# An attention and expert-routing kernel on eight cores: a copy moved to GpSimd, the first tile's similarities from centred rows, and new orders on every engine

## The chip, the cores and the metric

The kernel runs on the 8 cores of one Trainium2 chip. Each core has five engines with in-order queues: TensorE (PE; its weight loads are shown as PEld), VectorE (DVE), ScalarE (ACT), GpSimd (POOL) and SyncE (SP), the last only issuing DMAs here. They meet through semaphores. The time is the device time in microseconds of the slowest core, and the median of several executions is compared. All cores do the same work on different batches, and nothing passes between them.

## The reference

There are 16 batches of 256 rows with 128 columns, and a context of 64 rows for each batch. First comes cross-attention with 16 heads of size 8, then a layer of 1024 experts that are chosen per row by keys:

```python
x = x + attention(layernorm(x), ctx, W_Q, W_K, W_V, W_O)      # 16 heads, softmax over 64 keys
z = layernorm(x)
n = z * rsqrt(mean(z * z) + eps) * norm_w
q = (n @ wq)                                  # 8 heads, 2 sides, 128
sim = einsum(q, keys)                         # per head: 32 numbers on either side
s1, i1 = top_k(sim[0], 16);  s2, i2 = top_k(sim[1], 16)
score = s1[:, None] + s2[None, :]             # 256 sums; the 16 best are kept
hidden = gelu(n . expert_down[index]) * relu(score)
x = x + sum(hidden * expert_up[index])
```

## The kernel before, in words

Each core has two batches of 256 rows, in 4 tiles of 128 rows: tiles 0 and 1 are batch 0, tiles 2 and 3 batch 1. The weights `wq` and the keys are folded into one matrix `sim_w` of 128x512 (`fold_keys`, `turn_folded`), so that one product (`similarities`) gives a tile's similarities: 8 heads, 2 sides, 32 numbers.

Attention of a tile: VectorE takes mean and variance (`norm_in`), GpSimd the inverse root (`inverse_root(0, t)`), VectorE scales (`scale_in`), TensorE turns and projects (`turn_y`, `project_q`), scores in two halves (`score`), VectorE subtracts the peak (`find_peak`, `shift_scores`), TensorE turns the scores (`turn_scores`), ScalarE takes exponentials (`exps`), TensorE attends (`attend`), VectorE divides (`divide`), TensorE turns and projects again (`turn_attn`, `add_x`, `project_out`).

Routing of a tile: `norm_attended` (mean and variance), `inverse_root(1, t)`, `scale_attended` (writes `xn`), `turn_norm`, `copy_norm` (writes `xnT`), `similarities`. ScalarE copies the similarities twice out of PSUM: whole (`copy_sims`) and rounded to the type fp32r (`copy_high`). GpSimd subtracts the one from the other (`split`), and TensorE turns high and low parts together (`turn_sims`, copied by `copy_simsT`). VectorE sorts the eight largest of each side (`sort`, for four heads at a time), GpSimd makes a list of candidate sums (`pair_cands`), and VectorE finds the 16th best (`find_best`, the cut; four heads each).

Per tile and head, 32 times in all: `pair` makes all 1024 sums in two PSUM banks by a product of `simsT` with the 0/1 matrix `spread`; ScalarE's `find_below` makes a mask of those under the cut (128x1024); TensorE's `lower` adds a huge negative number where the mask is set, in the same banks; then either VectorE adds what is above zero to the tile's sum (`add_kept`, 24 heads) or ScalarE writes it to a place of its own (`keep`, 8 heads), which GpSimd adds for tiles 2 and 3 (`add_more`). In the end of a tile: `turn_kept`, `gate` (times the gelu of `hidden`), `mix` with `expert_up`, `finish` (adds x), and a DMA out.

Four slots of two PSUM banks hold `pair` and `lower`; a slot is free again when its `add_kept` or `keep` is done. Nothing schedules at run time: the order on each engine is written out by hand as a list of calls, the bank of each product stands in a table (`PLACES`), and `KEEP_WARM` says before which products TensorE multiplies zeros (`claim`, line 306). `warm_up` does eight such products at the start. The code for tiles in `RAW_TILES` and `HIGH_ON_POOL` stands in the kernel before, with both tuples empty.

Of the kernel before, what the change touches and what calls it, by code (L numbers as in the profile page):

```python
# [1047 lines left out]
```

How the kernel before makes its waits and increments, by code:

```python
            def claim(*name):  # L298
                b, n = PLACES[name], WIDTH.get(name[0], 1)
                for of, count in sorted({of for of in held_by[b:b + n] if of is not None}):
                    pe.wait_ge(drained[of], count)
                drains[b] += 1
                held_by[b:b + n] = [(b, drains[b])] * n
                for k in range(KEEP_WARM.get(name, 0)):
                    pe.matmul(bank(b), zeros[:], zeros[:].unsqueeze(1).to_broadcast([P, BANK // P, P]), start=True, stop=True)
                return bank(b, n)
# [7 lines left out]
            def was_read(*name):  # L315
                p = products[name]
                pe.wait_ge(p.done, p.drains)
# [1 line left out]
            def warm_up():  # L320
                pe.wait_ge(zeros_ready, 1)
                for n in range(WARM_UPS):
                    pe.matmul(bank(WARM_BANK), zeros[:], zeros[:].unsqueeze(1).to_broadcast([P, BANK // P, P]), start=True, stop=True)
# [1 line left out]
            def fold_keys(part):  # L325
                if part == 0:
                    claim("folded")
                    pe.wait_ge(routing_loaded, 32)
                for n in range(SETS):
                    h, side = divmod(SETS * part + n, 2)
                    mm = pe.matmul(bank(PLACES["folded",])[n * NK:(n + 1) * NK, part * D:(part + 1) * D],
                                   keysT[:, h, side, :], wqT[:, 2 * h + side, :], start=True, stop=True)
                if part == SETS - 1:
                    give(mm, "folded")
```

## Time and profile before

| | us |
|---|---|
| median of 3 runs (lowest to highest) | 96.72 (96.41 to 97.05) |
| the profiled execution | 97.01 |
| its span, slowest core (all cores 94.5 to 95.2) | 95.2 |
| busy: PE, DVE, ACT, POOL | 88.0, 78.1, 67.2, 44.7 |
| 32 masks on ACT (`find_below`, line 674) | 34.4 |
| 24 `add_kept` on DVE (line 961) | 29.1 |
| 64 products of `pair`, 64 of `lower` (lines 476, 486) | 23.2, 19.0 |
| 24 keep-warm products (line 306) | 8.7 |

The span is from the first to the last instruction of the slowest core; the profiled execution's own time is 1.8 us longer. Busy times of matmuls overlap, so that 24 keep-warm products with 8.7 us of busy time take less than that from their neighbours. A mean duration is not the distance from one instruction to the next: distances are read from start times, or from the chain of waits, which counts each microsecond once.

### The profile page before, as it was taken

Reading aid. Unit: us, or ns where it says so; the run is one execution under the profiler, and the core shown is the slowest. Engines: PE = TensorE matmul, PEld = TensorE weight load, DVE = VectorE, ACT = ScalarE, POOL = GpSimd, SP = SyncE. Lnnn points to the kernel's source line nnn. Section 1 sums busy time; section 2 is a strip of 40 time slices with the busy share of each in tenths; the row PEclk is TensorE's granted clock in tenths of the full one; section 3 lists DMA queues with packets and bytes.
Section 4 is the critical chain, followed back from the end, with each engine's and each line's share of the span. In section 5 each row is a group of like instructions: output and inputs, shape, how many; then the busy total and the mean of one; then the engine's idle time right before and its main releaser. Section 6 shows DMA issues by size and latency. Waiting matters only on the chain.

```text
span 95.2 us, 1926 instructions; the slowest of 8 cores (94.5 to 95.2 us)
## 1 busy us (share of the span) xinstructions
PE 88.0 (92%) x572; PEld 59.9 (63%) x572; DVE 78.1 (82%) x300; ACT 67.2 (71%) x100; POOL 44.7 (47%) x116
## 2 busy tenths in 40 slices
PE   5959999999999999999999996989889899999990
PEld 2234587878999535469877865732434357769990
DVE  0069999959958999999899999699998786999941
ACT  5004422765799998889489999999999999872000
POOL 1026850101889020258988898899706309000000
PEclk9999999999999999999999999999999999999999
DMA  0978988100000000000000000000000000000010
GB/s 13 250 138 265 315 318 208 43 0 0 3 7 0 0 0 0 3 3 0 7 0 3 3 25 0 0 0 0 7 0 0 3 0 0 0 0 0 28 34 28
DMA packets 2026, 4.06 MB, mean 43 GB/s; under 512 B 224, under 2 KB 1376, under 8 KB 1888
## 3 DMA queue, kind: packets, MB, share of 16 engines
q1 hardware_dynamic: 1728, 3.28, 12.3%
q0 software_dynamic: 144, 0.52, 2.2%
q10 hardware_dynamic: 144, 0.13, 0.7%
q8 instruction: 5, 0.08, 0.4%
q14 instruction: 5, 0.04, 0.2%
HBM read 3.67 MB, written 0.26 MB: 41 GB/s over the span
## 4 chain that ended last, share of the span: by engine, by line
PE 51%; DVE 15%; POOL 11%; ACT 9%; issue 7%; DMA 4%; POOLq 0%; DVEq 0%; ACTq 0%
DVE probsT L961 9%; PE psum L505 8%; PE psum L486 8%; PE psum L476 8%; ACT below L674 6%; DMA x_in<-in_x 4%; PE psum L306 4%; PE psum L466 4%; PE psum L495 3%; PE psum L376 3%; PE psum L400 3%; POOL sims_hl L748 2%; PE psum L439 2%; POOL cands L777 2%; PE psum L386 2%
## 5 line engine op out<-in xcount | busy, mean ns | idle before, releaser
L674 ACT ACTIVATE below<-psum,best 128x1024 bf16<-128x1024 f32 x32 | 34.4, 1128 | 1.8 <-PE psum L476 1.6
L961 DVE SCALAR_TENSOR_TENSOR probsT<-psum,probsT 128x1024 f32<-128x1024 f32 x24 | 29.1, 1218 | 2.6 <-PE psum L486 1.6
L476 PE MATMUL psum<-spread,simsT 128*128 128x512 f32 x64 | 23.2, 453 | 1.2 <-DVE probsT L961 1.1
L486 PE MATMUL psum<-below,below_ident 128*128 128x512 bf16 x64 | 19.0, 383 | 0.6 <-ACT below L674 0.6
L476 PEld LDWEIGHTS psum<-spread,simsT 128*128 128x128 f32 x64 | 10.6, 189 | 7.1 <-DVE probsT L961 5.1
L731 POOL TENSOR_TENSOR rstd<-var_eps,neg_half 128x1 f32<-128x1 f32 x8 | 4.4, 552 | 10.0 <-DVE var_eps L818 9.5
L486 PEld LDWEIGHTS psum<-below,below_ident 128*128 128x128 bf16 x64 | 4.4, 99 | 7.1 <-ACT below L674 4.2
L306 PE MATMUL psum<-zeros 128*128 128x512 bf16 x24 | 8.7, 388 | 0.1
L505 PEld LDWEIGHTS psum<-up,geluT 128*128 128x128 f32 x64 | 7.9, 192 | 1.0 <-issue 0.5
L400 PEld LDWEIGHTS psum<-v_blocks,probsT 128*128 128x128 f32 x64 | 7.9, 191 | 0.9 <-issue 0.5
L466 PEld LDWEIGHTS psum<-xnT,downT 128*128 128x128 f32 x64 | 7.8, 192 | 0.5
L505 PE MATMUL psum<-up,geluT 128*128 128x128 f32 x64 | 8.1, 276 | 0.0
L748 POOL TENSOR_TENSOR sims_hl<-sims,sims_hl 128x512 fp32r<-128x512 f32 x4 | 5.1, 1272 | 6.3 <-ACT sims_hl L659 6.3
L466 PE MATMUL psum<-xnT,downT 128*128 128x128 f32 x64 | 8.0, 276 | 0.0
L400 PE MATMUL psum<-v_blocks,probsT 128*128 128x18 f32 x64 | 8.0, 258 | 0.0
L926 DVE MATCH_REPLACE8 cands_rest<-best,cands 128x87 f32<-128x87 f32 x32 | 7.1, 235 | 0.0
L904 DVE MAX8 sorted<-sims 128x8 f32<-128x32 f32 x64 | 6.7, 178 | 0.0
L790 POOL TENSOR_TENSOR probsT<-probsT,kept_even 128x1024 f32<-128x1024 f32 x2 | 4.8, 2378 | 3.9 <-ACT kept_even L681 3.8
L790 POOL TENSOR_TENSOR probsT<-probsT,scores 128x1024 f32<-128x1024 f32 x2 | 4.8, 2382 | 3.9 <-ACT scores L681 3.9
L877 DVE TENSOR_REDUCE peak<-psum 128x8 f32<-128x512 f32 x8 | 5.3, 684 | 1.2 <-PE psum L376 1.1
L607 ACT ACTIVATE probsT<-psum 128x512 f32<-128x512 f32 x8 | 4.7, 599 | 2.3 <-PE psum L386 2.3
L923 DVE MAX8 best<-cands 128x8 f32<-128x38 f32 x32 | 4.0, 186 | 2.3 <-POOL cands L781 2.3
(89 smaller groups left out, 156.2 us busy)
## 6 DMA issues: line engine op xcount, KB each, us to landing
wqT<-in_wqT SPq DMA_DIRECT2D x1, 1024.0 KB, 9.8
downT<-in_downT SPq DMA_DIRECT2D x1, 512.0 KB, 10.5
up<-in_up SPq DMA_DIRECT2D x1, 512.0 KB, 11.3
spread<-in_spread POOLq DMA_DIRECT2D x1, 512.0 KB, 5.6
x_in<-in_x SPq DMA_DIRECT2D x2, 128.0 KB, 4.3
keysT<-in_keysT SPq DMA_DIRECT2D x1, 256.0 KB, 6.6
out<-y_out SPq DMA_DIRECT2D x4, 64.0 KB, 1.6
for_kv<-in_for_kv SPq DMA_DIRECT2D x1, 195.5 KB, 4.1
```

What stands on the lines that cost most here:

```text
L306: pe.matmul(bank(b), zeros[:], zeros[:].unsqueeze(1).to_broadcast([P, BANK // P, P]), start=True, stop=True)
L400: mm = pe.matmul(ps[:, c * w:(c + 1) * w], probsT[:, t, s, n * P:(n + 1) * P], v_blocks[:, t // BATCH_TILES, c, :, :].rearrange("p a d -> ...
L466: mm = pe.matmul(ps[:, n * P:(n + 1) * P], downT[:, c * P:(c + 1) * P], xnT[:, t, :], start=True, stop=True)
L476: mm = pe.matmul(ps[:, s * BANK:(s + 1) * BANK], simsT[:, t, h, :], spread[:, s * BANK:(s + 1) * BANK], start=True, stop=h in DIRECT[t], s ...
L486: mm = pe.matmul(bank(b + s), below_ident[:], below[:, b // 2, s * BANK:(s + 1) * BANK], start=False, stop=True, skip_group_check=True)
L505: mm = pe.matmul(bank(PLACES["out", t])[:, 0:D], geluT[:, t, s, n * P:(n + 1) * P], up[:, HALF_CHUNKS * s + n, :], start=(s == 0 and n == ...
L674: nc.scalar.activation(below[:, p.bank // 2, :], p.ps[:], ACT.Relu, scale=-1.0, bias=best[:, t, h, TOP - 1:TOP]).then_inc(below_ready[p.ba ...
L748: nc.gpsimd.tensor_tensor(sims_hl[:, t, :, 1, :], sims[:, t].rearrange("p h s k -> p h (s k)"), sims_hl[:, t, :, 0, :].bitcast(F32), ALU.s ...
L790: nc.gpsimd.tensor_tensor(kept(t), kept(t), kept_more(t, n), ALU.add).then_inc(kept_summed[t], 1)
L904: k = step(nc.vector.max(sorted8[:, t, h, s, :], sims[:, t, h, s, :]))
L926: reached[t, h] = step(nc.vector.match_replace(cands_rest[:, h, :], best[:, t, h, 0:MAX8], cands[:, t, h, EDGE:CANDS], 0.0))
L961: ins = nc.vector.scalar_tensor_tensor(kept(t), p.ps[:], 0.0, kept(t), ALU.max, ALU.add)
```

## The change

Two edits and a new set of orders.

1. `HIGH_ON_POOL` holds all tiles. ScalarE's `copy_high` is gone; GpSimd's `pool_high` makes the rounded copy out of the `sims` in SBUF, after `copy_sims`, and then `split` runs as before.
2. `RAW_TILES` holds tile 0. For it VectorE writes `xn` as x minus its mean (`centre`), without the root. `similarities(0)` is made from that, and `copy_sims(0)` multiplies each row by the root. The experts' `hidden` needs the scaled rows: VectorE scales `xn` to `x_scaled` (`scale_attended(0)`), TensorE turns it on its own (`turn_scaled`), ScalarE copies (`copy_scaled`). `sort(0, *)` compares the copy in SBUF and not the PSUM bank.
3. `EPS_ON_DVE` also holds (1, 1): that eps is added on VectorE. The keep-warm products are 11 instead of 24.
4. All orders and bank numbers are new. Before, attention went through the tiles as 0, 2, 1, 3; now it goes 0, 1, 2, 3. The experts' heads of tile 1 start earlier, and tile 2 is finished before tile 1. Which heads ScalarE and VectorE take (`ACT_HEADS`) is unchanged.

```diff
-DVE_LAST = (7, 2, 6, 6)
-OUT_ORDER = (0, 1, 2, 3)
+DVE_LAST = (5, 7, 6, 7)
+OUT_ORDER = (0, 2, 1, 3)
-HIGH_ON_POOL = ()
-EPS_ON_DVE = ((0, 0), (1, 0))
-RAW_TILES, HALF_SIMS = (), ()
+HIGH_ON_POOL = (0, 1, 2, 3)
+EPS_ON_DVE = ((0, 0), (1, 0), (1, 1))
+RAW_TILES, HALF_SIMS = (0,), ()
 KEEP_WARM = {
-    ('attnT', 1): 1, ('hidden', 2, 0): 1, ('k', 0): 1, ('k', 1): 1, ('kept', 1, 1): 1, ('norm', 1): 1,
-    ('norm', 3): 1, ('pairs', 0, 6): 1, ('pairs', 1, 2): 1, ('pairs', 1, 4): 2, ('pairs', 1, 6): 1,
-    ('pairs', 2, 2): 1, ('pairs', 2, 4): 1, ('pairs', 2, 5): 1, ('probs', 0, 0): 1, ('q', 0): 2, ('simsT', 1, 0): 1,
-    ('simsT', 1, 1): 1, ('simsT', 3, 0): 2, ('y', 2): 2,
+    ('hidden', 2, 1): 1, ('pairs', 0, 1): 2, ('pairs', 3, 5): 1, ('probs', 0, 0): 2, ('proj', 2): 1,
+    ('scaled', 0): 2, ('simsT', 2, 0): 1, ('v', 0): 1,
 }
+PLACES.update({("scaled", *at): b for at, b in {
+    (0,): 4}.items()})
...
         @block.tensor
-            warm_up(); project_k(0); project_k(1); turn_y(0); project_q(0); project_v(0); score(0); turn_y(2)
+            warm_up(); project_k(1); turn_y(0); project_k(0); project_q(0); project_v(1); score(0); turn_y(1)
...
+            turn_scores(0, 1); fold_keys(0); fold_keys(1); fold_keys(2); attend(0, 1); turn_scores(1, 0); score(2)
+            turn_scores(1, 1); turn_attn(0); attend(1, 0); fold_keys(3); turn_y(3); attend(1, 1); project_q(3)
+            add_x(0); project_out(0); turn_folded(); turn_attn(1); score(3); add_x(1); turn_norm(0); project_out(1)
+            turn_scores(2, 0); similarities(0); turn_scores(2, 1); attend(2, 0); turn_norm(1); turn_scores(3, 1)
...
         @block.gpsimd
-            add_bias(2); inverse_root(0, 3); load_spread(); inverse_root(1, 0); split(0); pair_cands(0, 0)
-            pair_cands(0, 1); add_bias(3); inverse_root(1, 2); inverse_root(1, 1); split(2); pair_cands(2, 0)
+            add_bias(2); inverse_root(0, 3); add_bias(0); inverse_root(1, 0); inverse_root(1, 1); pool_high(0)
+            split(0); pair_cands(0, 0); pool_high(1); pair_cands(1, 0); split(1); inverse_root(1, 2); pair_cands(0, 1)
+            pool_high(2); split(2); pair_cands(2, 0); pair_cands(2, 1); add_bias(3); pair_cands(1, 1)
+            inverse_root(1, 3); add_more(2, 1); pool_high(3); split(3); pair_cands(3, 0); add_more(2, 2)
...
         @block.vector
+            norm_attended(0); centre(0); find_peak(3, 1); norm_attended(1); scale_attended(0); shift_scores(3, 1)
+            find_peak(3, 0); scale_attended(1); shift_scores(3, 0); sort(0, 0); sort(0, 1); sort(1, 0); divide(2)
+            find_best(0, 0); sort(1, 1); norm_attended(2); find_best(1, 0); scale_attended(2); divide(3)
+            add_kept(0, 2); add_kept(0, 1); find_best(0, 1); add_kept(0, 3); sort(2, 0); sort(2, 1); add_kept(0, 4)
+            add_kept(0, 7); add_kept(1, 2); find_best(2, 0); add_kept(0, 6); add_kept(0, 5); norm_attended(3)
+            find_best(2, 1); scale_attended(3); gate(0, 1); gate(0, 0); find_best(1, 1); sort(3, 0); finish(0)
...
+            finish(2); add_kept(1, 6); add_kept(1, 4); add_kept(3, 2); add_kept(1, 7); add_kept(3, 3); add_kept(3, 4)
+            add_kept(3, 6); gate(1, 0); add_kept(3, 7); gate(1, 1); gate(3, 0); gate(3, 1); finish(1); finish(3)
```

The order of instructions on GpSimd, first as it was, behind `pair_cands(0,0)`: the nine rows of `pair_cands(0,1)`, then the bias of tile 3 and the root of tile 2.

```order
L757 TENSOR_SCALAR margin<-top_sim 128x4
L759 TENSOR_TENSOR lists_low<-sorted8,margin 128x64
L766 TENSOR_TENSOR cands<-sims,lists_low 128x4x32
L767 TENSOR_TENSOR cands<-sims,lists_low 128x4x32
L768 TENSOR_TENSOR cands<-sorted8,lists_low 128x4x7
L770 TENSOR_TENSOR cands<-sorted8,lists_low 128x4x8
L777 TENSOR_TENSOR cands<-sorted8,lists_low 128x4x7
L777 TENSOR_TENSOR cands<-sorted8,lists_low 128x4x8 x2
L781 TENSOR_TENSOR cands<-cands,not_top 128x4x32
L737 TENSOR_TENSOR x_bias<-x_in,for_out 128x128
L728 TENSOR_SCALAR var_eps<-mean_var 128x1
L731 TENSOR_TENSOR rstd<-var_eps,neg_half 128x1
```

Now, in the same place. First comes the cast of tile 1 (`pool_high`, line 742), then the nine rows of `pair_cands(1,0)`, the split of tile 1 (line 748) and the eps of tile 2; `pair_cands(0,1)` comes only behind the root that follows.

```order
L742 CAST sims_hl<-sims 128x8x64
L757 TENSOR_SCALAR margin<-top_sim 128x4
L759 TENSOR_TENSOR lists_low<-sorted8,margin 128x64
L766 TENSOR_TENSOR cands<-sims,lists_low 128x4x32
L767 TENSOR_TENSOR cands<-sims,lists_low 128x4x32
L768 TENSOR_TENSOR cands<-sorted8,lists_low 128x4x7
L770 TENSOR_TENSOR cands<-sorted8,lists_low 128x4x8
L777 TENSOR_TENSOR cands<-sorted8,lists_low 128x4x7
L777 TENSOR_TENSOR cands<-sorted8,lists_low 128x4x8 x2
L781 TENSOR_TENSOR cands<-cands,not_top 128x4x32
L748 TENSOR_TENSOR sims_hl<-sims,sims_hl 128x8x64
L728 TENSOR_SCALAR var_eps<-mean_var 128x1
```

What moved: a cast, a whole pairing, a split and a root now stand between the two pairings of tile 0.

On TensorE, the end of the program before: lines 495 are the transposes of the kept sums (four are one `turn_kept`), lines 505 the mixes (four are one `mix`), 476 and 486 `pair` and `lower`.

```order
L495 MATMUL psum<-for_q,probsT 128x128 x4
L476 MATMUL psum<-spread,simsT 128x512 x2
L495 MATMUL psum<-for_q,probsT 128x128 x4
L486 MATMUL psum<-below,below_ident 128x512 x2
L476 MATMUL psum<-spread,simsT 128x512 x2
L486 MATMUL psum<-below,below_ident 128x512 x2
L505 MATMUL psum<-up,geluT 128x128 x4
L495 MATMUL psum<-for_q,probsT 128x128 x4
L486 MATMUL psum<-below,below_ident 128x512 x2
L505 MATMUL psum<-up,geluT 128x128 x8
L495 MATMUL psum<-for_q,probsT 128x128 x8
L505 MATMUL psum<-up,geluT 128x128 x12
```

Now:

```order
L486 MATMUL psum<-below,below_ident 128x512 x4
L476 MATMUL psum<-spread,simsT 128x512 x2
L486 MATMUL psum<-below,below_ident 128x512 x2
L476 MATMUL psum<-spread,simsT 128x512 x2
L486 MATMUL psum<-below,below_ident 128x512 x2
L495 MATMUL psum<-for_q,probsT 128x128 x4
L486 MATMUL psum<-below,below_ident 128x512 x2
L495 MATMUL psum<-for_q,probsT 128x128 x4
L505 MATMUL psum<-up,geluT 128x128 x4
L495 MATMUL psum<-for_q,probsT 128x128 x8
L505 MATMUL psum<-up,geluT 128x128 x12
```

What moved: the transposes and mixes of tile 2 have gone out of this end to places before `pair(3, 5)` and among the pairs behind it; behind the last `lower` (line 486) of before stood two mixes, two transposes' worth of tile 3 and three mixes, and now stand one transpose and one mix of tile 1 and then the same two transposes and three mixes.

On VectorE, around the first cut (lines 923 to 930 of before, 924 to 931 of the change). Before, behind the first half's sort of tile 0:

```order
L890 RECIPROCAL rsum<-psum 128x16
L892 TENSOR_TENSOR attn<-psum,rsum 128x128
L904 MAX sorted8<-sims 128x8 x8
L911 TENSOR_TENSOR not_top<-psum,sorted8 128x128
L915 TENSOR_REDUCE top_sim<-sorted8 128x4
L923 MAX best<-cands 128x8 x4
L926 MATCH_REPLACE cands_rest<-best,cands 128x87 x4
L930 MAX best<-cands_rest 128x8 x4
L890 RECIPROCAL rsum<-psum 128x16
L892 TENSOR_TENSOR attn<-psum,rsum 128x128
L923 MAX best<-cands 128x8 x4
L926 MATCH_REPLACE cands_rest<-best,cands 128x87 x4
```

Now, from the same sort's last row on:

```order
L916 TENSOR_REDUCE top_sim<-sorted8 128x4
L905 MAX sorted8<-sims 128x8 x8
L912 TENSOR_TENSOR not_top<-sims,sorted8 128x128
L916 TENSOR_REDUCE top_sim<-sorted8 128x4
L905 MAX sorted8<-sims 128x8 x8
L912 TENSOR_TENSOR not_top<-psum,sorted8 128x128
L916 TENSOR_REDUCE top_sim<-sorted8 128x4
L891 RECIPROCAL rsum<-psum 128x16
L893 TENSOR_TENSOR attn<-psum,rsum 128x128
L924 MAX best<-cands 128x8 x4
L927 MATCH_REPLACE cands_rest<-best,cands 128x87 x4
L931 MAX best<-cands_rest 128x8 x4
```

What moved: `sort(1, 0)` and, out of sight above these rows, `divide(1)`, `norm_attended(1)` and `scale_attended(1)` stand before the first cut instead of behind it; the comparison of line 912 reads `sims` for tile 0.

## Rows read from the trace of the kernel before

**Rows 1.** The page, section 1: busy us, share of span, instructions.
```profile
PE 88.0 (92%) x572; PEld 59.9 (63%) x572; DVE 78.1 (82%) x300; ACT 67.2 (71%) x100; POOL 44.7 (47%) x116
```

**Rows 2.** Table by stretches: length, PE, PEld, DVE, ACT, POOL busy, granted clock, DMA.
```profile
22.00:30.00 8.00, 8.00 (x71) 7.70 (x70) 6.79 (x43) 6.98 (x14) 6.05 (x20) 1.00 0.01 3
29.64:89.05 59.41, 56.69 (x318) 36.52 (x317) 54.56 (x216) 52.48 (x68) 32.64 (x78) 1.00 0.01 2
75.00:89.05 14.05, 13.65 (x82) 9.52 (x81) 12.88 (x14) 10.17 (x11) 2.37 (x1) 1.00 0.00 1
```

**Rows 3.** Timeline of VectorE and TensorE at the end: start us, length us.
```profile
87.83 1.22 DVE L961 SCALAR_TENSOR_TENSOR probsT<-psum,probsT 128x1024 f32<-128x1024 f32 x1
...
89.20 1.06 PE L495 MATMUL psum<-for_q,probsT 128*128 128x128 f32 x8
90.10 2.84 PE L505 MATMUL psum<-up,geluT 128*128 128x128 f32 x24
```

**Rows 4.** Timeline, tile 0 from its similarities to its first cut.
```profile
22.23 0.60 ACT L637 ACTIVATE sims<-psum 128x512 f32<-128x512 f32 x1 [1.33 <-PE psum L439]
...
23.46 1.27 POOL L748 TENSOR_TENSOR sims_hl<-sims,sims_hl 128x512 fp32r<-128x512 f32 x1 [4.27 <-ACT sims_hl L659]
...
27.19 0.44 POOL L781 TENSOR_TENSOR cands<-cands,not_top 128x128 f32<-128x128 f32 x1
...
28.95 0.69 DVE L930 MAX8 best<-cands_rest 128x8 f32<-128x87 f32 x4
```

**Rows 5.** Chain of waits, 9 to 22 us: start us, us on the chain, what.
```profile
9.13 0.54 PE psum L306 x2
...
16.77 0.11 PE psum L409
...
17.49 0.30 PE psum L420 x2
...
18.67 0.44 PE psum L386 x4
...
19.41 0.84 PE psum L400 x8
...
21.14 1.07 PE psum L439 x2
```

**Rows 6.** VectorE's waits from 29.64 to 89.05: us in total, times, longest.
```profile
DVE probsT L961 <- PE psum L486: 1.6, 2, 0.8
DVE best L923 <- POOL cands L781: 1.4, 3, 0.7
```

**Rows 7.** Groups by line and shape on GpSimd: count, busy us, mean ns.
```profile
L748 POOL TENSOR_TENSOR sims_hl<-sims,sims_hl 128x512 fp32r<-128x512 f32 x4 | 5.1, 1272 | 6.3 <-ACT sims_hl L659 6.3
...
L715 POOL COPY v_blocks<-for_kv 128x16 f32<-128x16 f32 x2 | 0.3, 206 | 0.0
```

**Rows 8.** The same view, VectorE's groups of `scale_attended`, `norm_attended` and `divide`.
```profile
L823 DVE TENSOR_SCALAR xn<-psum,mean_var,rstd 128x128 f32<-128x128 f32 x4 | 1.6, 399 | 0.0
...
L814 DVE BATCH_NORM_AGGREGATE mean_var<-stats 128x2 f32<-128x6 f32 x8 | 1.5, 182 | 0.3
...
L892 DVE TENSOR_TENSOR attn<-psum,rsum 128x128 f32<-128x128 f32 x4 | 1.2, 291 | 0.1
L812 DVE BATCH_NORM_STATS2 stats<-psum 128x6 f32<-128x128 f32 x4 | 1.2, 288 | 0.1
...
L890 DVE RECIPROCAL rsum<-psum 128x16 f32<-128x16 f32 x4 | 1.0, 242 | 0.1
```

**Rows 9.** Timeline of VectorE, two sorts of tile 1 in a row.
```profile
49.26 0.83 DVE L904 MAX8 sorted<-sims 128x8 f32<-128x32 f32 x8
...
50.48 0.84 DVE L904 MAX8 sorted<-sims 128x8 f32<-128x32 f32 x8
```

**Rows 10.** Timeline of ScalarE, five masks back to back.
```profile
62.21 5.13 ACT L674 ACTIVATE below<-psum,best 128x1024 bf16<-128x1024 f32 x5
```

**Rows 11.** Timeline of TensorE, the eight warm-ups.
```profile
0.98 3.60 PE L323 MATMUL psum<-zeros 128*128 128x512 bf16 x8 [0.98 <-POOL zeros L792]
```

More of the change, by code:

```diff
@@ L511, in _ @@
             masks = [0] * SLOTS
-            warm_up(); project_k(0); project_k(1); turn_y(0); project_q(0); project_v(0); score(0); turn_y(2)
-            project_v(1); project_q(2); turn_scores(0, 0); score(2); turn_y(1); attend(0, 0); project_q(1)
-            turn_scores(0, 1); fold_keys(0); fold_keys(1); fold_keys(2); attend(0, 1); score(1); add_x(0)
-            turn_attn(0); fold_keys(3); turn_y(3); project_out(0); turn_scores(2, 0); turn_folded(); turn_scores(2, 1)
-            project_q(3); attend(2, 0); turn_norm(0); score(3); similarities(0); attend(2, 1); turn_scores(1, 0)
@@ L518, in _ @@
-            turn_scores(3, 0); turn_scores(1, 1); attend(1, 0); turn_sims(0, 1); turn_sims(0, 0); turn_scores(3, 1)
-            attend(1, 1); hidden(0, 0); pair(0, 0); turn_attn(2); add_x(2); attend(3, 0); pair(0, 3); attend(3, 1)
-            lower(0, 0); project_out(2); pair(0, 6); lower(0, 3); pair(0, 4); turn_attn(1); lower(0, 6); pair(0, 2)
-            lower(0, 4); pair(0, 1); add_x(1); project_out(1); lower(0, 2); turn_norm(2); pair(0, 5); lower(0, 1)
-            similarities(2); turn_attn(3); lower(0, 5); turn_norm(1); pair(0, 7); add_x(3); similarities(1)
@@ new lines, in _ @@
+            add_x(0); project_out(0); turn_folded(); turn_attn(1); score(3); add_x(1); turn_norm(0); project_out(1)
+            turn_scores(2, 0); similarities(0); turn_scores(2, 1); attend(2, 0); turn_norm(1); turn_scores(3, 1)
+            turn_scores(3, 0); similarities(1); turn_sims(0, 0); turn_sims(0, 1); attend(2, 1); pair(0, 0); pair(0, 2)
+            hidden(1, 0); turn_attn(2); attend(3, 0); add_x(2); project_out(2); attend(3, 1); lower(0, 0); pair(0, 1)
+            lower(0, 2); turn_scaled(0); turn_sims(1, 0); lower(0, 1); turn_norm(2); pair(0, 3); hidden(0, 1)
@@ new lines, in _ @@
+            pair(1, 0); similarities(2); lower(0, 3); pair(0, 4); lower(1, 0); hidden(2, 1); pair(0, 7); lower(0, 4)
+            pair(1, 2); lower(0, 7); turn_sims(2, 0); lower(1, 2); pair(0, 6); pair(0, 5); turn_attn(3)
+            turn_sims(1, 1); hidden(0, 0); lower(0, 6); turn_sims(2, 1); pair(2, 1); lower(0, 5); pair(2, 0); add_x(3)
+            project_out(3); lower(2, 1); hidden(1, 1); lower(2, 0); turn_kept(0, 0); turn_kept(0, 1); pair(2, 5)
+            turn_norm(3); pair(1, 1); similarities(3); mix(0, 0); pair(1, 3); mix(0, 1); lower(2, 5); lower(1, 1)
@@ L535, in product @@
+            lower(3, 3); pair(3, 6); lower(3, 4); pair(3, 7); lower(3, 6); turn_kept(1, 0); lower(3, 7)
+            turn_kept(1, 1); mix(1, 0); turn_kept(3, 0); turn_kept(3, 1); mix(1, 1); mix(3, 0); mix(3, 1)
         def product(engine, *name):
@@ new lines, in _ @@
+            exps(1, 0); exps(1, 1); copy_attn(0); copy_y(3); copy_folded(); copy_q(3); copy_attn(1); copy_sim_w()
+            copy_norm(0); exps(2, 0); copy_sims(0); exps(2, 1); copy_norm(1); copy_x1(0); exps(3, 1); exps(3, 0)
+            copy_x1(1); copy_sims(1); copy_simsT(0, 0); copy_simsT(0, 1); switch(); copy_attn(2); gelu(1, 0)
+            find_below(0, 0); find_below(0, 2); keep(0, 0); find_below(0, 1); copy_scaled(0); copy_x1(2)
+            copy_simsT(1, 0); copy_norm(2); find_below(0, 3); gelu(0, 1); find_below(1, 0); copy_sims(2)
@@ L988, in _ @@
[L988 to L992 removed]
+            norm_in(0); scale_in(0); norm_in(1); block_k(0); scale_in(1); block_k(1); norm_in(2); find_peak(0, 0)
```

96 lines of the change are left out of this document (38 added, 58 removed), and 6 rows, old and new, of the table PLACES.

## The prediction

> **What bounds the kernel now.** I read the page's summary first: TensorE is busy 92% of the 95.2 us span, VectorE 82%, ScalarE 71%, GpSimd 47% [rows 1]. Such shares are means over stages, so the table by stretches comes next. Between the end of the first cut (`find_best(0,0)`, 29.64 us) and that of the last `add_kept` (89.05 us) three engines are nearly full at once, with 56.7, 54.6 and 52.5 us of 59.4, and GpSimd has 26.8 us free [rows 2]. The reader is to see there that relieving one engine alone does little. The timeline gives what lies around that stretch. Behind it is a fixed tail: after the last `add_kept` come two transposes of tile 3 and three mixes, and the span ends 6.15 us later [rows 3]. Ahead of it is a chain from the first tile's similarities: ScalarE copies them until 22.83, GpSimd splits from 23.46, its candidates are paired at 27.63, and VectorE ends the cut at 29.64 [rows 4]. The chain of waits from 9 to 22 us is TensorE work back to back, with six of its pieces standing for the rest [rows 5]. Last come VectorE's own waits inside the long stretch: 1.6 us for `lower`, 1.4 us for candidates [rows 6].
>
> **The change in the same frame.**
>
> *Start of the stretch.* Tile 1 now stands beside tile 0, so TensorE does one more transpose of scores (0.44), one more `attend` (0.84), one `turn_attn` (0.11), and one `add_x` and one `project_out` (0.30 each) before the first similarities: 2.0 us [rows 5]. Three keep-warm products stand there instead of seven, 0.27 us each [rows 5]: minus 1.1. The first tile now waits for its mean alone and not for the root; I cost this at nothing, because `turn_folded`, `turn_attn(1)`, `score(3)` and `add_x(1)` stand between `project_out(0)` and `turn_norm(0)` and hide either. The new order also asks for the second batch's rows of x later; in this trace VectorE never waits for that batch, so I count nothing. The copy of the similarities so ends at 22.83 + 0.9 = 23.75. The high part then leaves ScalarE for GpSimd. On ScalarE it took 0.5 of the 0.63 us between that copy and the split [rows 4]. The cast of 128x512 on GpSimd has no row. Its bounds are 0.2 us, that engine's copy of 128x16, and 1.27 us, its subtraction of the same shape with two inputs; I take 0.9, nearer to the row of its own shape [rows 7]. It can't be a gain on GpSimd itself, where it is new work. The Trainium skill (GPSIMD Engine Reference, 4.1 Engine selection and 3.1) says that one-input work runs there at about line rate and gives 769 ns for 512 elements; the sum would be 0.1 us lower by it. First cut: 0.9 (TensorE) + 0.9 (cast) − 0.5 (ScalarE's copy) = **+1.3**, at 30.95 us.
>
> *VectorE.* Ahead of the first cut now stand `divide(1)` (0.24 + 0.29), `norm_attended(1)` (0.29 + 0.18), `scale_attended(1)` (0.40) [rows 8] and `sort(1,0)` (1.22 from one sort to the next [rows 9]), which stood behind it. One more `finish` falls inside the stretch, an addition of 128x128 out of PSUM like the 0.29 of `divide`. Together 0.53 + 0.47 + 0.40 + 1.22 − 0.29 = minus **2.3**. The 24 `add_kept`, seven further cuts and five gates stay in number. There was room ahead: VectorE worked 6.8 of the 8 us from 22 to 30 [rows 2]. The extra scaling (0.40, as the row of `xn`), the centring of the same size, and the eps step of one column fall there too; if that room were gone they would add 0.6 us to the start.
>
> *ScalarE.* In the stretch it loses three high copies, one `copy_sims`, one `copy_norm`, one `copy_attn` and one `copy_x1`, and gains `copy_scaled`: at 0.5 us for each of the four large ones, about 2.2 us less, beside 32 masks of 1.0 us each [rows 10]. I count no gain of its own for this, but its masks come sooner.
>
> *TensorE.* Eight keep-warm products stand in the stretch instead of sixteen (minus 2.2) and `similarities(1)` has gone ahead of it (minus 1.1 [rows 5]); `turn_scaled` comes in (0.1). 56.7 − 3.2 = 53.5 us. Toward the end, two transposes and two mixes of tile 2 now stand before the last eight heads: 1.06 + 1.9 us by the rows of the tail [rows 3], out of the last 14.05 us, in which TensorE was busy 13.65 [rows 2]. Behind the last `add_kept` stand the same two transposes and three mixes: 6.15 us as now.
>
> *Waits.* VectorE's 1.6 us for `lower` came where TensorE was fullest; both that engine and ScalarE are relieved, so I take half away (−0.8). The 1.4 us for candidates stay, and I add 0.3 for the queue on GpSimd (below). The bounds are none of these 3.0 us left, and all of them.
>
> *Sum.* 1.3 − 2.3 − 0.8 + 0.3 = −1.5 us. The profiled execution took 97.01 us, so 95.5; the median of the runs, 96.72, lies 0.3 below the profiled one, which makes **95.2 us**.
>
> **Against this change.** For tile 0 the comparison `not_top` now reads the similarities from SBUF and not from PSUM, beside a GpSimd that splits; no row of before has this pair. At worst it would wait for a split, 1.27 us [rows 7]; at best nothing. I take nothing, since `sort(0,0)` and the split both end near 26.0. The Trainium skill (SBUF — State Buffer, Who interferes with whom) says that a VectorE instruction with two SBUF inputs contends with a GpSimd instruction that reads SBUF, as an exclusive lock; by it the time would be up to 96.5. I count this inside the next case.
>
> **The rivals.**
>
> *No difference.* The waits all stay and the cast costs 1.27, so the start slips by 1.65: 1.65 − 2.3 = −0.7, 96.0 us; with the late comparison it reaches 97.3. For it: three engines are full [rows 2], and their waits on one another may only change places. Against it: what VectorE has lost from the stretch goes where it had gaps. 26%.
>
> *A larger gain.* The relief of TensorE (3.2 us) and ScalarE (2.2 us) frees VectorE of all 1.6 us and of half the 1.4: 1.3 − 2.3 − 2.3 = −3.3, 93.4 us. For it: VectorE alone then sets the pace. Against it: queues that run in order seldom go without gaps. 17%.
>
> *Slower, by GpSimd's queue.* Cast (0.9), `pair_cands(1,0)` (2.9), `split(1)` (1.3) and a root of tile 2 (0.75, about) now stand ahead of `pair_cands(0,1)`, which followed `pair_cands(0,0)` at once. From 28.9 it ends only at 37.6. VectorE gets to `find_best(0,1)` at 30.95 plus a sort, a `norm_attended`, a cut of 2.0, a scaling, a `divide` and two `add_kept` (2.4), that is at 37.9: a margin of 0.3 us. Behind a late cut wait VectorE's additions, with them TensorE's banks, and ScalarE's masks. The point is where GpSimd's work costs 0.3 us more than I take; a second such place is `find_best(3,0)`, as the scaling of tile 3 now stands behind `find_best(2,1)` on VectorE. Two waits of 1.25 us each beyond the sum's would give 97.7. For it: the cuts for tile 0's heads 4 to 7 come some 7 us later than now. Against it: GpSimd had 26.8 us free [rows 2], and there are masks of tiles 0 and 1 to fill the time. 11%.
>
> *Slower, by TensorE's clock.* The eight warm-ups take 3.60 us, 0.45 each, and a keep-warm product later 0.27 [rows 5, 11]: the lower and the higher of the levels 1.2 and 2.4 GHz, while the throttle's granted clock is 1.00 [rows 2]. Thirteen of 24 keep-warm products are gone, five of them net before the first transpose of scores, where TensorE waits for inputs. If work of the first 10 us, about 2.5 us of it, ran at the lower level, it would take twice as long: 97.7. Against it: from 9 us on there is no hole. 4%.
>
> **The numbers.** Forecast 42%, no difference 26%, larger gain 17%, slower 15%. A measurement of this kernel can tell about 1% (0.97 us) from no change, so faster is under 95.75 us and slower over 97.7. The forecast's own spread crosses 95.75 at one side, about a fifth of it; the slower cases lie partly within 1%: faster 0.55, same 0.32, slower 0.13. The range goes from the larger gain to past the case of no difference, 93.5 to 96.9, and leaves out most of the slower cases and the extreme of the gain.
>
> **What would show it.** The first cut ends near 31 us; the cast takes 0.9 us; the last `add_kept` ends near 87.6; VectorE's busy share between them is above the 92% of now; its waits for `lower` shrink, and TensorE is no longer full in the last 14 us of the stretch. It is wrong if VectorE's waits for candidates sum to over 3 us, if the first cut ends after 32 us, or if products between 7 and 10 us take twice their time.

## The result, and the profile after

The changed kernel takes 98.67 us (median of 3 runs, 98.65 to 98.73) against 96.72 before: ratio 1.0206, 95% interval 1.0177 to 1.0236. The forecast was 95.2 us, in a range to 96.9. It was wrong, and on the other side. The profiled execution took 98.73 us with a span of 96.9. Ratios here and below are of undisturbed executions, so that one can lie apart from the ratio of two medians.

The busy shares do not show it. They stand against [rows 1] and are of core 3, the slowest; the second row is the granted clock of core 4 in 40 slices, in tenths:

```profile
PE 88.9 (92%) x560; PEld 60.3 (62%) x560; DVE 78.9 (81%) x302; ACT 66.2 (68%) x97; POOL 47.2 (49%) x119
...
PEclk9996559999999999999999999999999999999999
```

TensorE has twelve instructions less than before and is busy for longer. The digits 6 5 5 say that the granted clock of core 4 was near half in three slices, 7.3 to 14.5 us (a slice is 96.9 / 40 = 2.42 us). The spans by core come next, with the mean granted clock:

```profile
core 0: 93.9 us, clock 1.000
core 1: 96.3 us, clock 1.000
...
core 3: 96.9 us, clock 1.000
core 4: 96.9 us, clock 0.964
```

One core of eight runs in 93.9 us, the rest in 95.9 to 96.9. All cores run the same program, so the two kinds can be laid side by side. TensorE on core 4 from the start (start us, length us, what, and in brackets the idle time before with what ended it):

```profile
0.99 3.60 PE L323 MATMUL psum<-zeros 128*128 128x512 bf16 x8 [0.99 <-POOL zeros L792]
5.29 0.43 PE L347 MATMUL psum<-for_kv 128*128 128x64 f32 x2 [0.71 <-DMA for_kv<-in_for_kv]
6.36 0.30 PE L360 MATMUL psum<-for_q,y 128*128 128x128 f32 x1 [0.63 <-DVE y L824]
...
7.97 1.24 PE L376 MATMUL psum<-k_blocks,qT 32*128 32x256 f32 x8
...
12.04 1.06 PE L386 MATMUL psum<-for_q,scores 128*128 128x128 f32 x4
...
14.47 1.14 PE L400 MATMUL psum<-v_blocks,probsT 128*128 128x18 f32 x8
```

The same on core 3, whose granted clock reads 1.000:

```profile
5.11 0.69 PE L347 MATMUL psum<-for_kv 128*128 128x64 f32 x2 [0.53 <-DMA for_kv<-in_for_kv]
6.42 0.45 PE L360 MATMUL psum<-for_q,y 128*128 128x128 f32 x1 [0.62 <-DVE y L824]
...
8.58 1.23 PE L376 MATMUL psum<-k_blocks,qT 32*128 32x256 f32 x8
```

And on core 0:

```profile
6.24 0.30 PE L360 MATMUL psum<-for_q,y 128*128 128x128 f32 x1 [0.92 <-DVE y L824]
...
7.85 0.71 PE L376 MATMUL psum<-k_blocks,qT 32*128 32x256 f32 x8
...
10.09 0.65 PE L386 MATMUL psum<-for_q,scores 128*128 128x128 f32 x4
...
11.52 1.04 PE L400 MATMUL psum<-v_blocks,probsT 128*128 128x18 f32 x8
```

The kernel before at this place, on its slowest core:

```profile
5.35 0.43 PE L347 MATMUL psum<-for_kv 128*128 128x64 f32 x2 [0.46 <-DMA for_kv<-in_for_kv]
...
6.80 0.30 PE L360 MATMUL psum<-for_q,y 128*128 128x128 f32 x1 [0.63 <-DVE y L823]
...
8.41 0.71 PE L376 MATMUL psum<-k_blocks,qT 32*128 32x256 f32 x8
```

The score (line 376) takes 1.24 us on core 4 and 0.71 on core 0, four transposes (386) 1.06 and 0.65. Before, the first score took 0.71 us on every core. So TensorE ran the first score at 1.2 GHz on seven of the eight cores, and at 2.4 on one. There are two ways into this. On cores 4, 5 and 7, whose granted clock reads 0.963 or 0.964, the first transpose (360) took 0.30 us: TensorE had risen to the upper level by then, and fell back from it. On cores 1, 2, 3 and 6, which read 1.000, that transpose took 0.45 us: TensorE had not risen yet, and only did so at 12 to 14 us. The first product with `v_blocks` (400) starts at 11.52 on core 0 and 14.47 on core 4: 2.95 us, of which 0.12 was there at the first score. Nothing else on TensorE separates them, and the loss is over soon after: the third score, at 18.56 on core 4, takes 0.71 us again.

From there to the end the cores agree. The first cut ends at 31.37 us on core 0 and 34.43 on core 4, the last `add_kept` at 87.70 and 90.76: 56.33 us on both, 59.41 before. The table by stretches, with the columns of [rows 2], for core 0:

```profile
31.37:87.70 56.33, 52.34 (x291) 33.83 (x295) 52.60 (x203) 49.77 (x61) 33.76 (x81) 1.00 0.01 3
73.70:87.70 14.00, 11.97 (x65) 7.44 (x64) 12.03 (x13) 9.89 (x10) 4.41 (x2) 1.00 0.02 5
```

Against [rows 2] VectorE is busy 2.0 us less in the long stretch (52.60 for 54.56) and idle 1.1 us less, 93% busy for 92%. TensorE is busy 4.4 us less, and in the last 14 us only 11.97 for 13.65. So the time went thus, for the slowest core: first cut 4.8 us later (34.43 for 29.64), stretch 3.1 shorter, tail 6.14 as the 6.15 of [rows 3]: +1.7 us, and the spans say 96.9 for 95.2. Of the 4.8 us, 3.06 separate cores 4 and 0.

VectorE's waits in the stretch on core 4, against [rows 6] (us in total, times, longest):

```profile
DVE y_out L978 <- PE psum L505: 1.4, 1, 1.4
DVE probsT L962 <- PE psum L486: 0.5, 1, 0.5
DVE xn L824 <- POOL rstd L731: 0.2, 1, 0.2
```

The 1.4 us for candidates are gone, `lower` went from 1.6 to 0.5, and a wait of 1.4 has come in: `finish(2)` for `mix(2,1)`.

Tile 0 up to its first cut on core 0, against [rows 4]:

```profile
23.26 0.69 ACT L635 ACTIVATE sims<-psum,rstd 128x512 f32<-128x512 f32 x1 [0.34 <-PE psum L439]
...
24.01 0.61 POOL L742 CAST sims_hl<-sims 128x512 fp32r<-128x512 f32 x1 [0.80 <-ACT sims L635]
24.77 1.27 POOL L748 TENSOR_TENSOR sims_hl<-sims,sims_hl 128x512 fp32r<-128x512 f32 x1
...
25.70 0.49 DVE L912 TENSOR_TENSOR not_top<-sims,sorted 128x128 f32<-128x128 f32 x1
26.43 0.20 POOL L757 TENSOR_SCALAR margin<-top_sim 128x4 f32<-128x4 f32 x1 [0.39 <-DVE top_sim L916]
27.05 0.29 DVE L912 TENSOR_TENSOR not_top<-sims,sorted 128x128 f32<-128x128 f32 x1
...
30.68 0.69 DVE L931 MAX8 best<-cands_rest 128x8 f32<-128x87 f32 x4
```

The copy ends at 23.95 (forecast 23.75; with the root in it, it takes 0.69 for 0.60). The cast takes 0.61 us. The first comparison out of SBUF takes 0.49 us while the split runs, the second 0.29. The pairing at 26.43 waits 0.39 for `top_sim`, VectorE's, and not for the split, which ended at 26.04.

### The profile page after: what moved, and what is told of

Read it like the earlier page. It is cut to its first block, busy times and chain, and to the rows that moved or that the text cites. A ratio compares the mean times of both kernels' runs of the same rounds, so it can differ in the third digit from the quotient of the medians.

```text
span 96.9 us, 1902 instructions; the slowest of 8 cores (93.9 to 96.9 us)
## 1 busy us (share of the span) xinstructions
PE 88.9 (92%) x560; PEld 60.3 (62%) x560; DVE 78.9 (81%) x302; ACT 66.2 (68%) x97; POOL 47.2 (49%) x119
## 4 chain that ended last, share of the span: by engine, by line
PE 45%; DVE 33%; POOL 8%; issue 7%; DMA 4%; DVEq 0%; POOLq 0%
DVE probsT L962 19%; PE psum L505 8%; PE psum L476 5%; PE psum L486 5%; DMA x_in<-in_x 4%; PE psum L400 4%; PE psum L376 3%; PE psum L495 3%; PE psum L466 3%; PE psum L386 2%; DVE sorted L905 2%; PE psum L365 2%; DVE cands_rest L927 2%; PE psum L306 2%; PE psum L360 1%
## 5 line engine op out<-in xcount | busy, mean ns | idle before, releaser
L466 PE MATMUL psum<-xnT,downT 128*128 128x128 f32 x64 | 8.6, 277 | 0.5 <-DVE probsT L962 0.5
L931 DVE MAX8 best<-cands_rest 128x8 f32<-128x87 f32 x32 | 5.5, 236 | 0.0
L973 DVE TENSOR_TENSOR geluT<-psum,geluT 128x512 f32<-128x512 f32 x8 | 5.3, 682 | 0.2 <-PE psum L495 0.2
L884 DVE TENSOR_TENSOR scores<-psum,peak 128x512 f32<-128x512 f32 x8 | 5.3, 684 | 0.1
```

Of the source, the lines that this page charges most:

```text
L466: mm = pe.matmul(ps[:, n * P:(n + 1) * P], downT[:, c * P:(c + 1) * P], xnT[:, t, :], start=True, stop=True)
L884: nc.vector.tensor_tensor(scores[:, t, s, :].rearrange("p (g h k) -> p g h k", g=2, k=CTX), by_head(p), of_head.unsqueeze(3).to_broadcast( ...
L931: nc.vector.max(best[:, t, h, MAX8:TOP], cands_rest[:, h, :]).then_inc(cut_ready[q][t], 1)
```

## The experiments

Twelve runs followed, on three chips; each ratio is to the kernel before on the same chip (medians there 96.75, 96.99, 96.63). "Low" is a core whose first score takes over 0.75 us. The theory: the change is what the forecast said it was, plus a start in which TensorE falls to 1.2 GHz or stays there, because keep-warm products are gone. The rivals: it is the keep-warm products further on that are missed; or the gain was never there, lost to GpSimd's queue or to the new comparison.

| | median, us | ratio (95%) | spans | low |
|---|---|---|---|---|
| the change | 98.67 | 1.0206 (1.0177 to 1.0236) | 93.9 to 96.9 | 7 of 8 |
| e1, keep-warm at the start | 97.38 | 1.0032 (0.9991 to 1.0073) | 93.4 to 95.8 | 1 |
| e2, before without them | 103.34 | 1.0698 (1.0621 to 1.0775) | 95.2 to 102.2 | 8 |
| e3, keep-warm later | 98.72 | 1.0203 (1.0166 to 1.0240) | 93.5 to 97.1 | 7 |
| e4, twelve warm-ups | 96.04 | 0.9926 (0.9900 to 0.9952) | 93.1 to 94.2 | 0 |
| e5, e4 and `finish(2)` later | 96.58 | 0.9967 (0.9948 to 0.9986) | 93.8 to 94.6 | 0 |
| e6, e4 and high part on ScalarE | 97.01 | 0.9984 (0.9946 to 1.0022) | 93.0 to 94.2 | 0 |
| e7, e4 and tile 0 as the others | 96.85 | 0.9996 (0.9967 to 1.0026) | 93.2 to 94.4 | 0 |
| e8, four of e1's six products | 98.62 | 1.0171 (1.0114 to 1.0227) | 93.3 to 95.8 | 3 |
| e9, e5 and `lower(1,6)` first | 95.63 | 0.9904 (0.9879 to 0.9929) | 92.9 to 93.7 | 0 |
| e10, before, twelve warm-ups | 97.56 | 1.0090 (1.0071 to 1.0108) | 94.4 to 95.9 | 0 |
| e11, e4 again | 96.02 | 0.9937 (0.9918 to 0.9957) | 93.3 to 94.0 | 0 |
| e12, ten warm-ups | 96.42 | 0.9890 (0.9866 to 0.9914) | 93.0 to 94.0 | 0 |

"Low" and spans are of the profiled execution. In e2 two cores had 0.71 us for the first score and 1.24 for the second; they are counted. The ratios of e2 and e12 are of three executions each.

**e1, the products before back at the start.**

```diff
 KEEP_WARM = {
+    ('k', 0): 1, ('k', 1): 1, ('q', 0): 2, ('y', 1): 2,
```

> The changed kernel with six keep-warm products put back at the start: one each before k(0) and k(1), two before q(0), two before y(1), as the kernel before had them (there y(2)). Theory A (TensorE's clock): seven of eight cores ran their products between 7.5 and 14 us at half rate and cut 2 to 3 us later than core 0, whose span was 93.9. With the six products back every core should look like core 0: score(0) takes 0.71 us and not 1.24, the first cut ends near 31.4, spans 93.8 to 94.4, time about 95.7, ratio to before about 0.99. Theory B (GpSimd's queue and the tile order make the start late whatever the clock): six more products are six times 0.25 us of TensorE work or hidden, spans stay at 96 to 97, time 98.5 to 99.5.

Seven cores have 0.71 us and need 93.4 to 94.1; core 5 alone is low (the line numbers are one higher here). Its first transpose already took 0.45 us, and its span is 95.8:

```profile
8.96 1.14 PE L377 MATMUL psum<-k_blocks,qT 32*128 32x256 f32 x8
```

The cause is in the start, then. The expectation had every core up and 95.7 us; one core of eight stayed low and sets the time. The executions whose longest span was under 94.7 us took 96.19 to 96.64 us, those in which it was 95.6 or more, as core 5's here, 97.36 to 97.68.

**e2, the same products out of the kernel before.**

```diff
-('k', 0): 1, ('k', 1): 1,  ...  ('q', 0): 2,  ...  ('y', 2): 2
```

> The kernel before without its six keep-warm products ahead of k(0), k(1), q(0) and y(2), and nothing else changed. Theory A: it falls to the lower clock too, score(0) takes 1.24 us on most cores, and the time rises by 2 to 3 us, to about 99, ratio 1.02 to 1.03. Theory B: TensorE has less to do at the start, so the time stays (96.5 to 96.9) or falls a little.

Taking six products of 0.27 us each out of the kernel before made it 6.6 us slower. TensorE on core 1, whose span is 102.2 us:

```profile
8.05 1.24 PE L376 MATMUL psum<-k_blocks,qT 32*128 32x256 f32 x8
...
12.26 1.24 PE L376 MATMUL psum<-k_blocks,qT 32*128 32x256 f32 x8
...
20.08 1.23 PE L376 MATMUL psum<-k_blocks,qT 32*128 32x256 f32 x8
```

The expectation was 2 to 3 us. The lower level lasts longer than it said: on cores 1 and 5, both at 102.2 us, TensorE had not risen at the first transpose either (0.45 and 0.42 us) and stayed low until about 26 us. Why it lasts so long in this order stays open. Both orders are low without these products; for how long differs.

**e3, six keep-warm products behind the first cut instead.**

```diff
+    ('pairs', 1, 2): 1, ('pairs', 1, 4): 2, ('pairs', 2, 4): 1, ('kept', 1, 1): 1, ('norm', 3): 1,
```

> The changed kernel with six keep-warm products added behind the first cut (pairs(1,2), pairs(1,4) twice, pairs(2,4), kept(1,1), norm(3)) and none at the start. Theory A: it is the place that counts, so the time stays at 98.7 (98.4 to 99.1), with score(0) at 1.24 us on most cores. Rival A2 (the number of keep-warm products over the whole program, or the low count in the late part, costs the time): 96 to 97. Theory B: 98.7 as well.

Nothing: 98.72 us, and again seven low cores. As many products, at these later places, neither help nor harm. So it isn't their number, and at these five places it isn't the late part either.

**e4, four warm-ups more.**

```diff
-WARM_UPS = 8
+WARM_UPS = 12
```

> The changed kernel with 12 products of zeros at the very start instead of 8, none put back between the first products. They end near 5.5 us and not 4.6, so they fill the hole ahead of k(1) but leave that from 5.6 to 6.4 us. Theory A: if the hole ahead of the first products is what lets the clock fall, most cores stay at the upper level and the time is 95.7 to 96.5; if the holes between 5.6 and 8 us do it, it stays at 98.7. Theory B: 98.7 or a little more.

No core is low, and the kernel is faster than before by 0.7%. The start of e11, the same kernel on the chip of e9 to e12, on its slowest core:

```profile
0.98 5.30 PE L323 MATMUL psum<-zeros 128*128 128x512 bf16 x12 [0.98 <-POOL zeros L792]
6.08 0.49 PE L347 MATMUL psum<-for_kv 128*128 128x64 f32 x2
...
8.00 0.71 PE L376 MATMUL psum<-k_blocks,qT 32*128 32x256 f32 x8
```

The warm-ups end at 6.28 us instead of 4.59; the holes of 0.71 and 0.63 us of the change are gone, since the loads had landed by then. Yet the first score starts at 8.00, as on core 4 of the change (7.97): on this core the longer warm-up costs nothing, as it lies where TensorE waited for x and the keys. Against ten warm-ups it may cost 0.4 us (e12 below).

**e8, only four of e1's six products.**

```diff
+    ('q', 0): 2, ('y', 1): 2,
```

> The changed kernel with 8 warm-ups and only four keep-warm products put back: two before q(0) and two before y(1), none before k(0) and k(1). It fills the holes between 6.4 and 8 us but leaves that between 4.6 and 6.3 us. If the later holes decide, most cores stay at the upper level (score(0) in 0.71 us, spans near 94, 96 to 97 us); if the hole ahead of the first products decides, most cores have score(0) at 1.24 us or q(0) at twice its time and the time stays at 98 to 99.

Three cores of eight low instead of one in e1 and seven in the change. That is its shortest execution, 97.69 us; the other three took 98.5 to 98.9, so the time is that of the change within the interval. In these traces, more products went with fewer low cores, and the time sees only the slowest.

**e10, e11, e12: warm-ups on one chip.**

```diff
-WARM_UPS = 8
+WARM_UPS = 12      (e10 in the kernel before; e11 in the change)
+WARM_UPS = 10      (e12 in the change)
```

> The kernel before with twelve warm-ups instead of eight, and nothing else. If the twelve warm-ups help only by keeping TensorE at its upper level at 7 to 14 us, they do nothing here, since no core of before was at the lower level there: ratio 0.998 to 1.004, first scores 0.71 us, spans 94.6 to 95.3; four more warm-ups may even cost up to 0.5 us, if the loads were in before they end. If they help any kernel by themselves, the ratio is near 0.993, and the change would then be worth nothing.

> The same as e4 (the change with twelve warm-ups), to stand on one chip beside e9, e10 and e12: ratio 0.990 to 0.995, all first scores 0.71 us. If what e4 showed was of its chip alone, it lies elsewhere, near 1.003 as e1 did or near 1.02 as the change did, with cores at 1.24 us for a score.

> The change with ten warm-ups instead of eight. If the warm-ups act by the clock alone and ten do as well as twelve, the time is that of e11 or up to 0.4 us less, as the keys' projection would start sooner: ratio 0.988 to 0.994. If ten are too few on some cores, those show 1.24 us for a score and a span 2 to 3 us longer, and the ratio lies between 1.000 and 1.015.

e10 is the control. Twelve warm-ups make the kernel before slower, by 0.9%, where no change or at most 0.5 us was expected. Its keep-warm products stand behind them and no longer fill a hole, and on the slowest core the first score starts at 8.90 us for the 8.41 above; the first cut there ends 0.6 us later (30.22), and the stretch behind it is the same (59.45):

```profile
0.98 5.30 PE L323 MATMUL psum<-zeros 128*128 128x512 bf16 x12 [0.98 <-POOL zeros L792]
6.08 0.63 PE L306 MATMUL psum<-zeros 128*128 128x512 bf16 x1
...
8.90 0.71 PE L376 MATMUL psum<-k_blocks,qT 32*128 32x256 f32 x8
```

So warm-ups are no gain by themselves; they help where cores are low. e11 repeats e4 (0.9937 for 0.9926). In e12 the profiled execution has no low core, and its start on core 5 reads like core 4 of the change but for the first rows:

```profile
0.98 4.45 PE L323 MATMUL psum<-zeros 128*128 128x512 bf16 x10 [0.98 <-POOL zeros L792]
5.22 0.54 PE L347 MATMUL psum<-for_kv 128*128 128x64 f32 x2
6.33 0.30 PE L360 MATMUL psum<-for_q,y 128*128 128x128 f32 x1 [0.57 <-DVE y L824]
...
7.95 0.71 PE L376 MATMUL psum<-k_blocks,qT 32*128 32x256 f32 x8
```

The same products in the same places from 6.3 us on, with 0.30 us for the first transpose in both, and then 0.71 for 1.24 us. What they do from there on cannot be the difference; two cores alone would leave what came before or chance, and the counts (seven low cores of eight with eight warm-ups, none with ten or twelve) speak for the first. But of six executions three took 95.44 to 95.81 us, 0.4 less than e11, and three 97.04 to 98.92, and in those one or two cores each had a span of 95.2 to 96.9 and a granted clock of 0.963 to 0.982, much like cores 4, 5 and 7 of the change. No trace of them was kept, so that it is the same thing is not shown. With twelve warm-ups one execution of 48 looks so (e6: 99.21 us, core 3 at 97.4 and 0.965; none in e4, e5, e7, e9 and e11). The kernel before is not free of such executions: beside these runs it took 100.62 us once, with a core at 0.965, and 104.22 once, with four at 0.835 to 0.920.

**e6 and e7, the two edits undone on top of e4.** e6 gives the high part back to ScalarE; e7 treats tile 0 like the others, and loses with `turn_scaled` the two keep-warm products ahead of it.

```diff
-HIGH_ON_POOL = (0, 1, 2, 3)          e6; and copy_high(t) behind copy_sims(t)
+HIGH_ON_POOL = ()
-RAW_TILES, HALF_SIMS = (0,), ()      e7; and centre, turn_scaled, copy_scaled out
+RAW_TILES, HALF_SIMS = (), ()
```

> The changed kernel with 12 warm-ups, but the high part is again copied by ScalarE (copy_high right behind copy_sims) and not cast on GpSimd. Theory of the prediction: in the stretch ScalarE is not the bound, so its 2 us more cost little, and GpSimd's 0.7 us less per tile bring the cuts forward only where GpSimd is asked last: 95.8 to 96.4, against 96.04 with the cast on GpSimd. Rival (moving the copy carries the gain): 97 or more. Rival (the cast on GpSimd delays the cuts): 95.3 or less.

> The changed kernel with 12 warm-ups, with tile 0 normalised as the other tiles are: no centre(0), no turn_scaled, no copy_scaled, and scale_attended(0) in the place of centre(0), where it waits for GpSimd's root (0.55 us). The prediction costed the root at nothing. In the trace of the 12-warm-up kernel turn_norm(0) comes 0.6 us after the centring ends, so a root of 0.55 us plus its hand-overs (0.15 us) should just about fit: 95.9 to 96.4 if so; 96.6 or more if the root was on the path of the first cut.

The first cuts, of e6 and then of e7:

```profile
30.99 0.69 DVE L931 MAX8 best<-cands_rest 128x8 f32<-128x87 f32 x4
```

```profile
31.17 0.69 DVE L931 MAX8 best<-cands_rest 128x8 f32<-128x87 f32 x4
```

In e4 that row starts at 30.98, so the cast on GpSimd brings the first cut forward by 0.01 us, and the centred rows by 0.2, of which 0.14 was there at the first score (8.27 us in e7, 8.13 in e4). The spans say the same, 94.2 and 94.4 for 94.2. The device times do not: 0.9984 and 0.9996 of before, for 0.9926 (e4) and 0.9937 (e11). That is 0.5 to 0.7% more, the interval of e7 lies wholly above those of e4 and e11, and 97.01 us is where the expectation of e6 put the rival that moving the copy carries the gain, as 96.85 is over the 96.6 from which that of e7 had the root on the path of the first cut. The difference lies outside the spans: there the time is 2.4 to 3.0 us in most executions of these two, for 1.8 to 1.9 in e5 on the same chip. No trace shows why. So by span neither edit is worth over 0.2 us, and by device time the rival stands. By exclusion the shorter stretch lies in the orders, as far as the spans go; that they bring it was not tried by themselves, nor were both edits undone at once.

**e5, `finish(2)` behind `add_kept(1, 6)` on VectorE, with twelve warm-ups.**

```diff
-            finish(2); add_kept(1, 6); add_kept(1, 4);
+            add_kept(1, 6); finish(2); add_kept(1, 4);
```

> The changed kernel with 12 warm-ups, and VectorE's finish(2) moved one add_kept later, behind add_kept(1,6). In the changed kernel VectorE stands 1.4 us before finish(2) until the second mix of tile 2 is done, the longest wait it has between the first cut and the last add. Theory A1 (VectorE alone sets the pace of that stretch): 1.2 us of the 1.4 come off, spans near 92.9, time about 94.8, ratio to the kernel before 0.980. Rival (TensorE or ScalarE is next behind it): less than 0.5 us comes off, 95.6 to 96.0.

Neither 94.8 us nor the rival's 95.6 to 96.0 came, but 96.58. The wait was not removed, it changed its name and grew: the 1.4 us for `finish(2)` went, VectorE's waits for `lower` went from 0.5 to 2.9 us in the stretch, and the span from 94.2 to 94.6:

```profile
77.36 1.23 DVE L962 SCALAR_TENSOR_TENSOR probsT<-psum,probsT 128x1024 f32<-128x1024 f32 x1 [1.84 <-PE psum L486]
```

`lower(1,6)` stands behind `mix(2,1)` in TensorE's queue, so whichever of the two goes first on VectorE waits for that mix.

**e9, TensorE's order turned with it.**

```diff
-            pair(1, 4); mix(2, 1); lower(1, 6);
+            pair(1, 4); lower(1, 6); mix(2, 1);
```

> The kernel of e5 (twelve warm-ups, finish(2) behind add_kept(1,6)), and on TensorE lower(1,6) now stands ahead of mix(2,1). If the 1.8 us that e5 waited for lower(1,6) came from that mix ahead of it in TensorE's queue, the wait goes, and with it 1 to 1.4 us of the span against e4: spans near 92.8 and a ratio of about 0.982. If the place of finish(2) does not set the end (TensorE is full there anyway and VectorE only waits elsewhere), the wait comes back at a later row of VectorE and the ratio stays at 0.990 to 0.995.

The wait shrinks but leaves two pieces:

```profile
76.46 1.23 DVE L962 SCALAR_TENSOR_TENSOR probsT<-psum,probsT 128x1024 f32<-128x1024 f32 x1 [0.96 <-PE psum L486]
77.61 0.28 DVE L978 TENSOR_TENSOR y_out<-psum,x 128x128 f32<-128x128 f32 x1
78.28 1.23 DVE L962 SCALAR_TENSOR_TENSOR probsT<-psum,probsT 128x1024 f32<-128x1024 f32 x1 [0.39 <-PE psum L486]
```

Between e11 and e9 on one chip the median goes from 96.02 to 95.63 us and the stretch from 56.31 to 55.91 us, 0.4 and not the 1 to 1.4 expected. VectorE's waits sum to 2.2 us where e11 has 2.1 and e5 3.1: the turn gave back what e5 had lost, and took little of what the change has. The expected 0.982 did not come; 0.9904 is at the lower end of the rival's 0.990 to 0.995, and the wait came back at later rows of VectorE, as the rival said. The two turns together are worth about 0.4 us (the intervals of the ratios overlap, the longest spans are 93.6 to 94.0 and 94.0 to 94.5). In the table of the stretch VectorE is busy 0.15 us less and idle 0.25 us less; where that comes from, when the waits that the profile names are no less, stays open. It is the version with the lowest median, 1.0% under the kernel before (0.9904, 0.9879 to 0.9929).

## Why the prediction was wrong, step by step

**The step that failed** is the start of the stretch: the sum has no term for TensorE's level there, and the case "Slower, by TensorE's clock", which has it, was weighed at 4%. In place of +1.3 us the first cut came 4.8 us later on core 4, 3.06 of them by the level. The mechanism was named, its place (7 to 10 us) nearly right, its price 2.5 us where about 3 were measured, and its time 97.7 where 98.67 came. Its weight was wrong for a reason that can be read in the text: "from 9 us on there is no hole". On core 4 there is none from 7.97 on either, and the products from there to 14 us all ran at the lower level. That TensorE was busy then did not bring the upper level back for over 6 us. The case also thought only of a fall: four of the seven low cores had not risen since the warm-ups. And its granted clock of 1.00 is no witness for the start, as [rows 2] begin at 22 us.

**The keep-warm products, "minus 1.1".** This was the same step from the other side. They were booked as time saved, without asking what they had held up. e1, e4 and e2 measure it: with them 1.7% comes back, with more warm-ups 2.8%, and the kernel before loses 7.0% without them. (Ahead of the first transposes of scores seven became three, four fewer; the "five of them net" of the prediction is one too many.) What spoke for it was in the profile: [rows 5, 11] show both levels in one start, and TensorE of before already waits 0.46 us for the keys and 0.63 for `y` just where the products went.

The Trainium skill (TensorE: Matmul & The Clock Gate, Part 1: The HAM clock gate) says that how many matmuls run at the lower clock varies between runs of one kernel. The traces agree: the start of e3 is that of the change, and at the first transpose cores 0, 4, 5 and 7 had risen in the change, cores 0 and 7 in e3. They show more: it varied between the cores of one execution, seven to one.

**The rest of the sum, where the level held.** On core 0 of the change, and on e11's slowest core in brackets:

- First cut 31.37 (31.52) for the forecast 30.95: a miss of 0.4 (0.6). The similarities' copy ends 0.2 late, of which 0.1 is that with the root it takes 0.69 us and not 0.60. The pairing starts 2.48 us behind that copy for a forecast of 2.39 (1.99 before, where it started at 24.82, plus 0.9, minus 0.5). In these 2.48 us the cast took 0.61 and not 0.9, but that is no longer on the path: VectorE released the pairing, 0.39 us behind the split, and 0.2 of it is the comparison's 0.49 for 0.29, which "I take nothing" had left out. From there the cut takes 4.94 us for 4.82; the pairing's first instruction on the candidates has 0.53 for 0.41. Together 0.2 + 0.1 + 0.1.
- The Trainium skill (GPSIMD Engine Reference, 4.1 and 3.1) gives 769 ns for the cast's 512 elements. The trace has 610, so it ran faster than the page's figure, and much faster than the 0.9 us taken.
- The longer comparison stands beside a split on GpSimd. The Trainium skill (SBUF — State Buffer, Who interferes with whom) calls this contention, an exclusive lock. The trace agrees in kind and not in size: held back until the split's end at 26.04, the comparison would have ended at 26.33, and it ended at 26.19. Its price is 0.2 us.
- Last `add_kept` 87.70 (87.83) for 87.6; stretch 56.33 (56.31) for 56.65. VectorE's work fell by 2.0 for 2.3, its idle time by 1.1 for a forecast of 0.5. The waits for candidates vanished instead of staying, those for `lower` fell by 1.1 for 0.8, and `finish(2)` waits 1.4: none was named. Three misses nearly cancel; that the stretch came within 0.3 us of the forecast is in part luck.
- TensorE not full in the last 14 us: 11.97 of 14.00. VectorE over 92%: 93%. Tail 6.14 us. Span of core 0 93.9 (94.0) for 93.7.

**GpSimd's queue.** The rival at 11% did not come: in the stretch the waits for candidates fell to nothing, where 3 us was the mark.

With the upper level reached on every core, then, the change gives 0.6 to 0.7% with twelve warm-ups (e4, e11) and 1.1% in three executions with ten (e12), for the 1.6% forecast. Half a microsecond of the 1.5 went in the later first cut, and the medians of e4 and e11 lie at their profiled executions (96.04 and 96.07, 96.02 and 95.89) and not 0.3 below.

## What to carry to other kernels

A product that multiplies zeros is not waste to be booked as saved time. Where the first microseconds have waits for loads and the profile shows both durations of one instruction, ask of every product taken out there what level the work behind it will run at, and price the lower level over all of that work. Look at the first products after the warm-ups too, since TensorE may not have risen yet. On eight cores the slowest decides: in e1 one low core cost about 1 us, in the change seven cost 2.6 (98.67 for 96.04 in e4). Moving a wait on one engine only renamed it here while the producer's queue held the same two things in the same order; both orders had to be turned together, and even that gave back only a part.
